# Attention scores kept in PSUM until their split, with the first layer's experts laid between pieces of the heads

### Which function is being tuned?

```python
# _L0_attn_ref: 8 key/value heads, 2 query heads each, head size 128
qk = einsum('bthd,bshd->bhts', q, k) * scale
a = where(causal, qk ** 2 * exp(logG[:, :, :, None] - logG[:, :, None, :]), 0.0)
norm = sum(a, axis=-1) + 1e-06
y = einsum('bhts,bshd->bthd', a, v) / norm
s = y.reshape(B, T, H * R * D) @ Wc + bc
# _L0_ffn_ref: 32 routed experts (gate from a top-k choice), 2 shared ones
h = square(relu(xf @ w1.T)) @ w2.T
acc = acc + g[:, None] * h
```

### What does the change do?

Scores are multiplied by the square root of the decay in PSUM by VectorE (`apply_decay`), then ScalarE squares them twice: into `a_hi`, and in place in PSUM; VectorE subtracts the two (`a_low`). y and the norm also stay in PSUM. The norm is summed by TensorE over all four chunks, without GpSimd's sums of chunks. A head's output is formed for each head, not for each pair. The first layer's experts no longer follow the heads: two lie in head 1, three in head 2, five in each of heads 3 to 7, four after them. All of them have one PSUM bank for z; VectorE applies relu and the gate's square root in one instruction, ScalarE squares twice, and GpSimd makes the low half. The routing moves from heads 1 to 6 into heads 0 and 1. The splits of weights stand at set steps between these pieces. The core of the diff:

```diff
+SLOTS = 5
+
+
+def fills(h):
+
+    if h == 1:
+        return [0, None, None, 1, None]
+    if h == 2:
+        return [None, None, 2, 3, 4]
+    return [5 + (h - 3) * SLOTS + s for s in range(SLOTS)] if 3 <= h < HKV else [None] * SLOTS
+
+
+LAST_IN = fills(HKV - 1)[-1]
...
@@ -53,24 +77,30 @@
 COLS = 17
 
 
-CHUNKS = [(0, 0, 512), (1, 512, 384), (3, 896, 128), (2, 1024, 256)]
-TILES = [(0, 512), (512, 896), (896, 1280)]
-NTILE = len(TILES)
+CHUNKS = [(0, 512), (512, 384), (896, 256), (1152, 128)]
 CAUSAL = 1280
 
 
-AT_A, AT_DECAY = 0, REP * CAUSAL
+SCORES = [((0, 0),), ((1, 0),), ((2, 0), (2, 1)), ((3, 0), (3, 1)), ((0, 1),), ((1, 1),)]
+NSCORE = len(SCORES)
+SCORE_AT = [0]
+for of in SCORES:
+    SCORE_AT.append(SCORE_AT[-1] + sum(CHUNKS[j][1] for j, _ in of))
+A_AT = {(j, q): SCORE_AT[n] + m * CHUNKS[j][1] for n, of in enumerate(SCORES) for m, (j, q) in enumerate(of)}
+TURNS = (0, REP, 1)
...
+            def project(h, turn):
+
+                n = TURNS[turn]
+                if turn == 0:
                     wait_w(pe, "qk", h)
                     pe.wait_ge(xn_ready, HALVES)
-                bank = n % 2
-
-                after(pe, qk_ready, {0: 3 * h, 1: 3 * h - 1, 2: 3 * h + 1}[n])
-                for k in chunks:
+                if h == 0:
+                    after(pe, qk_ready, turn - 1)
+                elif turn:
+                    pe.wait_ge(qk_ready, 3 * h + turn)
+                else:
+                    after(pe, out_added, KC * (h - 1))
+                    if h == 2:
+                        pe.wait_ge(rt_copied, 1)
+                for k in range(KC):
                     at = (k * (REP + 1) + n) * DH
-                    mm = product3(pe, proj_ps[:, bank], w(w_hi, "qk", h, at), w(w_lo, "qk", h, at),
+                    mm = product3(pe, proj_bank(h, turn), w(w_hi, "qk", h, at), w(w_lo, "qk", h, at),
...
+            def scores(h, n):
+
+                if n == 0:
+                    pe.wait_ge(qk_ready, 3 * h + 2)
+                    if h == 0:
+                        pe.wait_ge(v_ready, TT)
+                if n == 2:
+                    pe.wait_ge(qk_ready, 3 * h + 3)
+                after(pe, a_ready, h * NSCORE + n - 1)
+                j, q = SCORES[n][0]
+                both = len(SCORES[n]) == REP
+                keys, queries = slice(j * P, (j + 1) * P), slice(j * P, T)
+                heads = slice(0, REP) if both else q
+                to = score_bank(h, n)
+                if both:
+                    to = to.rearrange("p (q t) -> p q t", q=REP)
+                mm = product3(pe, to, qk_hi[:, REP, keys], qk_lo[:, REP, keys],
+                              qk_hi[:, heads, queries], qk_lo[:, heads, queries], True, True)
+                mm.then_inc(scored, 1)
+
+            def norm(h, q):
 
                 i = h * REP + q
                 if i == 0:
+                    pe.wait_ge(decay_raw, 1)
+                after(pe, fixed, 3 * (i - 1) + 2)
+                pe.wait_ge(a_ready, h * NSCORE + (NSCORE if q else 4))
+                for j, (_, width) in enumerate(CHUNKS):
+                    at = A_AT[j, q]
+                    pe.matmul(norm_ps[:, T - width:T], ones_r[:, :], a_hi[:, at:at + width], start=(j == 0), stop=False)
+                    mm = pe.matmul(norm_ps[:, T - width:T], ones_r[:, :], a_lo[:, at:at + width], start=False, stop=(j == TT - 1))
+                mm.then_inc(summed, 1)
+
+            def weigh(h, q):
+
+                i = h * REP + q
+                if i == 0:
+                    pe.wait_ge(g_t_ready, 1)
+                if q == 0 and h == HKV // 2:
                     pe.wait_ge(v_ready, 2 * TT)
-                    pe.wait_ge(g_t_ready, 1)
-                after(pe, fixed, 3 * (i - 1))
-                for tile, (lo, hi) in enumerate(TILES):
-                    pe.wait_ge(a_ready, i * NTILE + tile + 1)
-                    for j, at, width in CHUNKS:
-                        if lo <= at < hi:
-                            head = slice(h * DH, (h + 1) * DH)
-                            product3(pe, acc_ps[:, q, T - width:T], v_hi[:, j, head], v_lo[:, j, head],
-                                     a_hi[:, q, at:at + width], a_lo[:, q, at:at + width], j == 0, j == 2)
-                after(pe, fixed, 3 * (i - 1) + 1)
-                pe.matmul(norm_ps[:, 0:P], ones_r[:, :], a_hi[:, q, 0:P], start=True, stop=False)
-                pe.matmul(norm_ps[:, 0:P], ones_r[:, :], a_lo[:, q, 0:P], start=False, stop=True)
-                pe.wait_ge(sum_ready, i + 1)
-                pe.matmul(norm_ps[:, P:T], ones_r[:, :], sum_hi[:, :], start=True, stop=False)
-                pe.matmul(norm_ps[:, P:T], ones_r[:, :], sum_lo[:, :], start=False, stop=True).then_inc(summed, 1)
-
...
+            def z_first(e):
+
+                after(pe, ex0.gated, e)
+                wait_w(pe, "e0", e)
+                for k in range(KC):
+                    mm = product3(pe, z_ps, w(w_hi, "e0", e, k * P), w(w_lo, "e0", e, k * P),
+                                  xn_hi[:, k], xn_lo[:, k], k == 0, k == KC - 1)
+                mm.then_inc(ex0.z_ready, 1)
+
+            def out_first(e):
+                if e == 0:
+                    pe.wait_ge(v_ready, 2 * TT)
+                pe.wait_ge(ex0.h_split, e + 1)
+                for chunk in range(KC):
+                    at = KC * P + chunk * P
+                    mm = product3(pe, acc_ps[:, chunk], w(w_hi, "e0", e, at), w(w_lo, "e0", e, at),
+                                  h_hi[:, e % H_SLOTS], h_lo[:, e % H_SLOTS], e == 0, e == N0 - 1)
+                    if e == N0 - 1:
+                        mm.then_inc(ex0.acc_ready, 1)
+                if e < N0 - 1:
+                    mm.then_inc(ex0.used, 1)
+
+            def fill(e):
+
+                if e is not None:
+                    z_first(e)
+                    if e:
+                        out_first(e - 1)
+
...
             for h in range(HKV):
-                last = h == HKV - 1
+                f, last = fills(h), h == HKV - 1
...
+                    output(h - 1, 0)
+                else:
+                    values(1, [2])
+                fill(f[2])
+                if h:
+                    output(h - 1, 1)
+                if h == 1:
+                    pe.wait_ge(out_added, KC)
+                    turn_gates(0, weight0, proj_ps)
                 if not last:
-                    project(h + 1, 0, [0])
-                    scores(h, 0, [2])
-                    project(h + 1, 0, [1])
-                else:
-                    output(h // 2 - 1, h % 2)
-                scores(h, 1, [0, 1])
-                early = h < 2
+                    project(h + 1, 0)
                 if h == 0:
                     values(1, [3])
-                if early:
-                    project(h + 1, 1)
-                elif not last:
-                    output(h // 2 - 1, h % 2)
-                scores(h, 1, [2])
-                if early:
-                    project(h + 1, 2)
-                weigh(h, 0)
-                if not early and not last:
+                fill(f[3])
+                if not last:
                     project(h + 1, 1)
                     project(h + 1, 2)
-                if last:
-                    pe.wait_ge(squared, QH * NTILE)
-                    z_products(ex0, 0)
-                    z_products(ex0, 1)
+                norm(h, 1)
                 weigh(h, 1)
-                if h == TURN_AT:
-                    pe.wait_ge(out_added, h - 1)
-                    turn_gates(0, weight0, out_ps)
-                if not last:
-                    scores(h + 1, 0, range(NTILE if h + 1 == HKV - 1 else 2))
-
-            def last_output():
-
-                for heads in ([0, 1], [2], [3]):
-                    for chunk in range(KC):
-                        if chunk == 1 and 0 in heads:
-                            pe.wait_ge(fixed, 3 * (QH - 1) + 1)
-                        output(HKV // 2 - 1, chunk, heads, norm_ps if chunk else out_ps)
-
-            experts(ex0, 2, last_output)
+                fill(f[4])
+            for e in TAIL[:-1]:
+                fill(e)
+            output(HKV - 1, 0)
+            fill(TAIL[-1])
+            output(HKV - 1, 1)
+            out_first(N0 - 1)
             layernorm()
             mixer()
-            experts(ex1, 0, mixer_out)
+            second_experts()
 
 
...
+            def square(h, n):
+                bank = score_bank(h, n)
+                act.wait_ge(decayed, h * NSCORE + n + 1)
+                act.activation(a_hi[:, SCORE_AT[n]:SCORE_AT[n + 1]], bank, ACT.Square, scale=DH ** -0.5)
+                act.activation(bank, bank, ACT.Square, scale=DH ** -0.5).then_inc(squared, 1)
 
...
+            def square_first(e):
+
+                if e is not None:
+                    act.wait_ge(ex0.gated, e + 1)
+                    after(act, ex0.used, e - H_SLOTS + 1)
+                    act.activation(h_hi[:, e % H_SLOTS], e_t[:, e % 2], ACT.Square)
```

(198 more changed lines are left out.)

539 lines of the change are left out of this document (241 added, 298 removed).

### What did one profiled run look like?

The page is one execution under the profiler, slowest core; times in us unless marked ns, Lnnn a source line. Parts: engine busy times, 40 slices in busy tenths (PEclk is TensorE's granted clock), DMA queues, the critical chain, the costliest instruction groups (busy, mean ns, idle before and its releaser), DMA issues.

```text
span 432.6 us, 5295 instructions; the slowest of 8 cores (418.5 to 432.6 us)
## 1 busy us (share of the span) xinstructions
PE 389.0 (90%) x1667; PEld 316.3 (73%) x1667; DVE 330.5 (76%) x492; ACT 232.2 (54%) x426; POOL 268.2 (62%) x241
## 2 busy tenths in 40 slices
PE   4999696988898889898998998998989999999994
PEld 4888484766787768777876776766768778888883
DVE  5477989999889988999874685775875896844534
ACT  3357374756574657563643454554656844444432
POOL 3528778798769876997464575765811345565451
PEclk9599786898688868887888899999999999999998
DMA  6502505030302020111556667567330236655401
GB/s 147 148 11 93 85 2 81 3 86 1 85 2 73 0 74 1 48 58 51 91 137 159 144 171 173 146 170 182 141 104 0 74 83 203 197 165 144 150 0 48
DMA packets 17500, 40.39 MB, mean 93 GB/s; under 512 B 2528, under 2 KB 3264, under 8 KB 17472
## 3 DMA queue, kind: packets, MB, share of 16 engines
q1 hardware_dynamic: 17472, 40.05, 35.5%
HBM read 39.40 MB, written 0.64 MB: 93 GB/s over the span
## 4 chain that ended last, share of the span: by engine, by line
PE 36%; DVE 35%; issue 14%; ACT 7%; POOL 5%; DMA 2%; SPq 0%; DVEq 0%; ACTq 0%; POOLq 0%
PE ring_ps L90 7%; PE ring_ps L91 7%; PE ring_ps L92 7%; DVE a_lo L1195 5%; PE acc_ps L90 4%; POOL scratch L1453 4%; DVE a_lo L1237 4%; PE acc_ps L92 4%; PE acc_ps L91 4%; DVE scratch L1251 3%; DVE a_hi L1193 3%; DVE y_lo L1222 3%; DVE scratch L1211 2%; ACT a_hi L839 2%; DVE scratch L1206 2%
## 5 line engine op out<-in xcount | busy, mean ns | idle before, releaser
L1453 POOL TENSOR_TENSOR scratch<-scratch 128x512 f32<-128x512 f32 x48 | 66.2, 1378 | 68.4 <-DMA scratch<-gates 34.2
L1412 POOL TENSOR_TENSOR w_lo<-w_raw,w_hi 128x512 fp32r<-128x512 f32 (+1 forms) x42 | 69.5, 1657 | 38.7 <-ACT w_hi L727 38.7
L90 PE MATMUL ring_ps<-xn_hi,w_hi 128*128 128x512 f32 (+1 forms) x208 | 85.4, 411 | 5.9 <-POOL w_lo L1412 5.1
L91 PE MATMUL ring_ps<-xn_lo,w_hi 128*128 128x512 f32 (+1 forms) x208 | 84.2, 405 | 0.0
L92 PE MATMUL ring_ps<-xn_hi,w_lo 128*128 128x512 f32 (+1 forms) x208 | 84.2, 405 | 0.0
L839 ACT ACTIVATE a_hi<-scratch 128x512 fp32r<-128x512 f32 x54 | 34.2, 632 | 84.0 <-DVE scratch L1251 78.6
L1237 DVE TENSOR_TENSOR a_lo<-scratch,a_hi 128x512 fp32r<-128x512 f32 x54 | 60.8, 1127 | 18.5 <-ACT a_hi L839 17.5
L1428 POOL TENSOR_TENSOR scratch<-scratch 128x384 f32<-128x384 f32 (+1 forms) x48 | 61.1, 1291 | 19.0 <-ACT scratch L801 18.5
L1251 DVE TENSOR_TENSOR scratch<-scratch,ring_ps 128x512 f32<-128x512 f32 x48 | 32.6, 680 | 43.9 <-POOL scratch L1453 43.9
L90 PEld LDWEIGHTS ring_ps<-xn_hi,w_hi 128*128 128x128 f32 x208 | 42.1, 203 | 17.3 <-DVE scratch L1251 6.7
L1439 POOL TENSOR_TENSOR scratch<-scratch 128x384 f32<-128x384 f32 (+2 forms) x48 | 45.8, 955 | 9.3 <-DVE sum_lo L1199 6.0
(11 more groups left out here) (226 smaller groups left out, 803.0 us busy)
## 6 DMA issues: line engine op xcount, KB each, us to landing
scratch<-gates SPq DMA_DIRECT2D x24, 512.0 KB, 5.6
w_raw<-in_w_e SPq DMA_DIRECT2D x34, 256.0 KB, 3.6
w_raw<-in_w_e SPq DMA_DIRECT2D x20, 384.0 KB, 3.4
w_raw<-in_w_qk SPq DMA_DIRECT2D x8, 384.0 KB, 3.5
wc_raw<-in_w_c SPq DMA_DIRECT2D x8, 256.0 KB, 2.7
scratch<-g_rows SPq DMA_DIRECT2D x7, 256.0 KB, 5.6
w_raw<-in_w_v SPq DMA_DIRECT2D x4, 256.0 KB, 4.2
w_raw<-in_w_mix SPq DMA_DIRECT2D x3, 256.0 KB, 3.1
```

Of the source, the lines that this page charges most:

```text
L90: pe.matmul(out, w_hi, x_hi, start=first, stop=False)
L91: pe.matmul(out, w_hi, x_lo, start=False, stop=False)
L1412: pool.tensor_tensor(w_lo[:, p % W_SLOTS, 0:width], w_raw[:, p % RAW_SLOTS, 0:width], w_hi[:, p % W_SLOTS, 0:width].bitcast(F32), ALU.subt ...
L1453: pool.tensor_tensor(act_io, act_io, ex.e_gate[:, r % 4], ALU.mult).then_inc(ex.gated, 1)
```

### How long did it take before?

| | |
|---|---|
| median of 3 runs, slowest core | 435.47 us (434.34 to 435.69) |
| profiled execution, its slowest core | span 432.6 us; cores 418.5 to 432.6 us |
| granted TensorE clock, mean of each core | 0.880 (cores 0, 1), 0.934 to 0.951 (cores 2 to 7) |
| busy over the span | PE 90%, DVE 76%, POOL 62%, ACT 54% |
| first and last square of a score tile (line 801) | 31.0 and 192.8 us |
| first and last high half of y (line 832) | 56.8 and 209.6 us |
| first relu or silu of an expert (line 845) | 207.1 us |

### What was predicted before the run?

Before, VectorE bound the heads and TensorE the experts; after, each head's chain takes the saving back. About +3 us (five heads), 9 us (heads 0 to 2) and 1 us (tail) sum to about +13 us: 448 us, 80% range 415 to 474 us.

### Did it help?

Run time went up by 4.4%.

The changed kernel takes 454.06 us (452.37 to 456.28, 4 runs) against 434.9 us; the ratio is 1.0445, 95% interval 1.0397 to 1.0493. It is slower. In some executions the four cores of one die run slower; medians are over all executions, ratios over those without such a die.

What follows compares the result with a forecast made beforehand.

Steps and rivals of the forecast that it cites:

- a chain in fixed order: Each head: score banks 2.5 us and more, norm about 3.5 us, outputs, projections and five experts in fixed order, taking the saving back.
- The head with five experts: Heads with five experts, followed step by step: 34 to 36 us each at full clock, of which TensorE needs 28 us.
- The fear that the clock would stay near 0.8: Head with five experts: at a clock near 0.8 TensorE alone would need 35 us.
- The other side of the forecast: Fills keep TensorE steadily busy at full clock, a five-expert head falls to 30 us, kernel near 415 us; faster 0.37.
- What a head with its experts was worth before: Kernel before: a head takes 20.4 us and an expert 2.8 us, so a head with five experts is worth 34.5 us.
- +3 us for heads 3 to 7: Five heads with five experts, 34 to 36 us each against 34.5 us before, give about +3 us.
- Heads 0 to 2, forecast +9 us: Head 0, with all the routing, and heads 1 and 2, with short fills, add about 9 us.
- The tail, forecast +1 us: End of the kernel: the tail's split output adds 1 us.
- the norm's 3,072 more columns per head: TensorE gets 3,072 more columns per head for the norm, about 1.4 us.

### Why was the prediction right, and which of its terms were not?

The forecast was 448 us and slower, the measured time 454.06 us against 434.9.

**The direction and the mechanism.** It said that each head would become a chain in fixed order that gives back what VectorE and GpSimd save. It did. VectorE's busy time fell by 84.5 us and GpSimd's by 90.6 us, and the kernel got 19 us longer. It named the fixed order of outputs and projections, but not the one bank that they share, and lending them a second one brought back most of the loss.

**The main cause.** Experts and heads side by side need their PSUM banks at the same time: one for z, the hidden product of an expert, and two for the experts' sums belong to the experts, which leaves the heads five of eight, and one of these serves all projections and outputs from head 1 on. The kernel before had two banks for projections and another for outputs. With the experts' z bank lent to the second projection of each head (and the first head's second output), and nothing else changed, the kernel took 438.2 us: 15.9 of the 19.2 us came back, more than with any other single edit. By the profiled slowest cores about 9.5 us of the gain lie in heads 0 to 2 and 6.7 us in heads 3 to 6. With all experts taken out from between the heads, a head took 37.6 us on the slowest core with one bank and 27.5 us with two. The Trainium skill, "PSUM — Partial Sum Buffer", section "Summary: rules for kernel authors", advises another bank for whoever reads PSUM while a matmul runs, with a semaphore guard by bank. With a single bank TensorE has no other to go to while the engines read, and the trace shows the price: a wait of 1.4 us before a projection, one copy for the high half (0.6 us), one subtraction for the low half (0.7 us) and the hand-overs between them.

**The head with five experts, forecast 34 to 36 us: measured 35.5 us.** The length was right. The fear that the clock would stay near 0.8 was not borne out: with experts in the gaps TensorE was granted 1.00 in heads 3 to 6. The other side of the forecast, a full clock and a head of 30 us, had the clock right and the head wrong. One part was too small: TensorE was busy 31.8 of the 35.5 us, where the forecast gave its work 28 us. So here the chain shows only as 3.7 us of waits, and TensorE's work is nearly as long as the head. Without experts between the heads the same kernel took 37.6 us per head on its slowest core at a clock of 0.68, and 33.2 us on core 6 of the same execution at 0.85. So five experts added 2.3 us to a head beside core 6, and took 2.1 us off beside the slowest core.

**What a head with its experts was worth before, taken as 34.5 us: it depends on the core.** The forecast put the experts' end at 303 us, as the account of the time before does, 2.8 us each. On the slowest core they ended at 319.1 us and took 3.22 each. With the heads' own time that makes 36.9 us for each of heads 3 to 7; on core 4 of the same execution (span 421.8 us) the experts took 2.88 each. The slowest core of before ran its first experts at a granted clock of 0.84 where core 4 had 1.00:

```profile
core 1: us, PE busy (x) PEld busy (x) DVE busy (x) ACT busy (x) POOL busy (x), PEclk, DMA share, GB/s
209.60:262.00 52.40, 50.19 (x191) 39.70 (x190) 37.63 (x42) 25.71 (x48) 32.93 (x24) 0.84 0.61 143
...
core 4: us, PE busy (x) PEld busy (x) DVE busy (x) ACT busy (x) POOL busy (x), PEclk, DMA share, GB/s
210.00:262.00 52.00, 51.54 (x220) 40.32 (x219) 45.61 (x49) 30.38 (x56) 40.48 (x27) 1.00 0.62 177
```

So the term "+3 us for heads 3 to 7" was -14.3 us on the slowest core. Against core 4 of before it is about -2 us (81.7 + 18.7 us of heads and 25 x 2.88 us of experts, 172.4 us, against 170.1 us). Head 7 alone, which projects for no next head, took 28.1 us and not the 34 to 36 us of the others.

**Heads 0 to 2, forecast +9 us: measured +31.0 us.** This is the term that failed. Head 0 ends 18.1 us later and heads 1 and 2 take 12.9 us more with their experts. They have no or few experts to hide the loop: TensorE waits 23.4 us in these three heads for the low halves of score tiles, which are now multiplied, squared twice and subtracted in two banks, and the second bank for projections leaves this wait as it is. They were granted 0.70 and 0.82 of the clock in heads 0 and 1, and some of their matmuls of 512 columns start 0.43 us apart in place of 0.23. With the routing pressed into head 0 left out the kernel took 447.25 us, 6.8 us less. With the second square of each score tile left out, and everything else as changed, the kernel took 445.5 us, 8.6 us less. Such gains overlap and do not add up: no set of runs splits the 31.0 us.

**The tail, forecast +1 us: measured +5.3 us.** In it stand four experts with one z bank, the low half on GpSimd (1.29 us) and the last output between them. Which of these costs the 5.3 us no run separated.

The two errors, 22 us too little in heads 0 to 2 and 17 us too much in heads 3 to 7, nearly cancelled. With the tail's 4 us the sum was 9 us short of the 21.9 us between the profiled executions, and 6 us short of the 19.2 us between the medians. The length of a head with five experts was well forecast; that the whole came out so close was in good part the luck of that cancelling.

**What stays open.** With two banks and the next head's first score tiles ahead of the division the kernel took 434.49 us, still 0.8% behind the kernel before by ratio. With the two banks alone the ratio was 1.0194, with an interval of 1.0064 to 1.0324, so what remained of the loss there is known only roughly. No run separated the norm's 3,072 more columns per head, which were only argued.

### What carries over to other kernels?

Before two stages are laid side by side, count the PSUM banks of both: where one bank must serve several products in turn, a pipeline becomes a loop of write, high half, low half, write, and engines that are half idle on average show it. Work laid into a loop's gaps can be nearly free (five experts changed a head of 33.2 to 37.6 us, depending on the core, to 35.5 us), but where there is no work to lay in, as in the first heads here, the longer loop is paid in full. Price the stage before on the core and at the clock that it really had, not at its best stretch.

### What did the hardware show that was not expected?

**The clock can multiply a removed wait, and how much depends on the core.** With no experts between the heads, the second bank took 4.4 us of TensorE's idle time out of a head of the slowest core, and the head got 10.1 us shorter: the granted clock rose from 0.68 to 0.88, and the same 88 matmuls were busy 19.9 in place of 25.6 us. Core 6 of the one-bank execution had nearly the same waits (11.6 us idle in place of 12.0) and was granted 0.85 in three of four heads and 0.76 in the fourth; there the second bank was worth 5.7 us. With two banks heads 2 to 6 took 27.4 to 28.3 us on all eight cores. In the chain, matmuls of 512 columns start 0.43 us apart after a pause and 0.23 us apart in the steady stretches. The Trainium skill, "TensorE: Matmul & The Clock Gate", section "What's actually happening", names two levels, 1.2 and 2.4 GHz; the trace agrees for the lower one (512 columns in 0.43 us are 1.2 per ns), and 0.23 us, 2.2 per ns, is somewhat slower than the upper one.

**A slower clock without any pause, on two cores of a die.** In the kernel before, on its slowest core, matmuls of the experts start 0.26 us apart, one behind the other (start, duration):

```profile
230.29 0.43 PE L92 MATMUL ring_ps<-xn_hi,w_lo 128*128 128x512 f32 x1
230.56 0.43 PE L90 MATMUL acc_ps<-a_hi,w_hi 128*128 128x512 f32 x1
230.82 0.43 PE L91 MATMUL acc_ps<-a_lo,w_hi 128*128 128x512 f32 x1
```

From 209.6 to 262.0 us cores 0 and 1 were granted 0.84 and cores 2 to 7 1.00. The Trainium skill, "TensorE: Matmul & The Clock Gate", section "Seeing it yourself", tells of a current limit that takes a whole die to 13/16 of the clock when three of its cores run dense matmuls. An estimate by that page makes 0.28 us of a distance of 0.23 us; the trace shows 0.26, between the two, and it does not agree on the whole die, since cores 2 and 3 kept 1.00. In 19 of 27 further executions of the kernel before, some cores had a mean clock below 0.90, and they always came in pairs (0 and 1, 2 and 3, 4 and 5, 6 and 7); in the four of the changed kernel no core's mean fell below 0.928. No run took the matmuls of single cores away, so whether this is that limit, and which kernels meet it, stays open here.
